# Gate rows broadcast in two parts instead of four, from a rolled loop on SyncE

## What was changed

The broadcast of a chunk is cut at experts 0-1 and 2-7 instead of 0-1, 2-3, 4-5, 6-7, so that a chunk has 4 issues of L280 instead of 8, with the same bytes. For chunks 2 and up SyncE waits once, ahead of the first part, for all 8 experts of chunk c-2 to be weighed, instead of ahead of each part for the experts up to the end of that part. VectorE waits for the gates at experts 0 and 2 only, through the same loop over `GATE_PARTS` in `weigh`. The Python loop over chunks 2 to 7 on SyncE becomes a hardware loop of three rounds with two chunks each, in which `c` is a register.

```diff
-GATE_PARTS = ((0, 2), (2, 4), (4, 6), (6, 8))
+GATE_PARTS = ((0, 2), (2, 8))
...
-        gbc_in = [[sem(f"gbc_in{s}{h}") for h in range(len(GATE_PARTS))] for s in range(2)]
+        gbc_in = [[sem(f"gbc_in{s}{h}") for h in range(2)] for s in range(2)]
...
                 if isinstance(c, int) and c < 2:
                     wait_alone(sp, (rows_out, 16 * (c + 1)))
                 else:
-                    wait_alone(sp, (rows_out, 16 * (c + 1)))
+                    wait_alone(sp, (rows_out, 16 * (c + 1)), (weighted, UNITS * (c - 1)))
                 for h, (first, last) in enumerate(GATE_PARTS):
-                    if c >= 2:
-                        wait_alone(sp, (weighted, UNITS * (c - 2) + last))
                     for r in range(2):
                         row = rows[ds(c, 1), :, :].rearrange("z (e r t) n -> (z r) e (t n)", e=EXPERTS, r=2)
                         sp.dma_start(gbc[r * CH:(r + 1) * CH, slot, first:last, :],
...
             spread_gates(1, 1)
-            for c in range(2, NCH):
-                spread_gates(c, c % 2)
-                store(c - 2)
+            with sp.Fori(0, (NCH - 2) // 2) as i:
+                for s in range(2):
+                    spread_gates(2 * i + s + 2, s)
+                    store(2 * i + s)
             store(NCH - 2)
```

## The computation

```python
t = _to_tokens(x)                       # 8192 tokens of 64 channels
n = _ln_t(t)
probs = jax.nn.softmax(n @ gate_w + gate_b)
top2_vals, top2_idx = jax.lax.top_k(probs, 2)
cw = zeros((N, 8)).at[arange(N)[:, None], top2_idx].add(top2_vals)
for e in range(8):
    h = jax.nn.gelu(n @ W1[e] + b1[e], approximate=False)
    acc = acc + cw[:, e, None] * (h @ W2[e] + b2[e])
x = _from_tokens(t + acc, x)
```

## Where the time went without the edit

| | |
|---|---|
| median of 3 executions | 195.29 us (195.12 to 196.03) |
| the profiled execution | 195.29 us, its span 193.5 us |
| TensorE busy | 166.3 us, 86% of the span |
| VectorE busy | 137.9 us, 71% |
| GpSimd busy | 127.8 us, 66% |
| ScalarE busy | 116.6 us, 60% |
| `gbc<-gate_rows` | 64 issues of 256.0 KB, median 5.5 us from issue to landing |

### Its profile

How to read it: one execution, slowest core, us unless ns; L and a number is a source line. 1 busy time by engine, 2 the same in 40 slices (tenths; PEclk the granted TensorE clock), 3 DMA queues, 4 the chain that set the end, 5 groups by cost and what they waited for, 6 DMA issues and landing times.

```text
span 193.5 us, 3933 instructions
## 1 busy us (share of the span) xinstructions
PE 166.3 (86%) x1214; PEld 84.4 (44%) x1214; DVE 137.9 (71%) x442; ACT 116.6 (60%) x153; POOL 127.8 (66%) x120
## 2 busy tenths in 40 slices
PE   2976259889974597997999999999999999999990
PEld 2974125546564343452443444444443444444420
DVE  0799999999788996885487486585684784344442
ACT  3365812446488284459866765775776767766640
POOL 7699125499991441646577776776677677777772
PEclk9999856999999579999999999999999999999999
DMA  5990000000000059498089289299299199298101
GB/s 165 334 131 0 3 0 2 2 2 0 3 0 0 3 129 224 105 240 189 7 204 229 67 215 225 60 223 227 77 237 225 51 231 212 71 227 200 56 0 54
DMA packets 16832, 22.39 MB, mean 116 GB/s; under 512 B 2856, under 2 KB 8624, under 8 KB 16816
## 3 DMA queue, kind: packets, MB, share of 16 engines
q1 hardware_dynamic: 16656, 22.04, 49.0%
q10 hardware_dynamic: 160, 0.15, 0.3%
HBM read 19.82 MB, written 2.36 MB: 115 GB/s over the span
## 4 chain that ended last, share of the span: by engine, by line
PE 55%; DVE 27%; ACT 7%; issue 5%; DMA 2%; POOLq 1%; POOL 1%; ACTq 0%; DVEq 0%
PE ps L1061 27%; PE ps L1078 26%; DVE xn L722 5%; DVE ssum L630 4%; DVE xn L642 3%; DMA cw<-in_conv_w 2%; DVE gbc L704 2%; ACT xn L459 2%; DVE gbc L709 1%; ACT hl L505 1%; DVE topi L802 1%; DVE gbc L714 1%; ACT work L431 1%; ACT xT L512 1%; PE ps L1030 1%
## 5 line engine op out<-in xcount | busy, mean ns | idle before, releaser
L412 POOL TENSOR_TENSOR x<-x,y_sb 128x512 f32 (+1 forms) x63 | 80.2, 1273 | 38.3 <-DVE y_sb L841 35.9
L558 ACT ACTIVATE work<-ps,bias_sb,w_back 128x1024 f32<-128x1024 f32 x64 | 76.8, 1204 | 36.1 <-PE ps L1061 36.0
L841 DVE SCALAR_TENSOR_TENSOR y_sb<-ps,bias_sb,gbc 128x512 f32<-128x512 f32 x64 | 48.0, 750 | 39.9 <-PE ps L1078 39.8
L1078 PE MATMUL ps<-work,w_sb 128*64 128x512 f32 x256 | 65.4, 592 | 0.1
L1061 PE MATMUL ps<-xT,w_hi 128*64 128x512 f16 x256 | 39.5, 389 | 1.1 <-ACT work L558 1.1
L1061 PE MATMUL ps<-xT,w_lo 128*64 128x512 f16 x256 | 38.8, 383 | 0.0
L1061 PEld LDWEIGHTS ps<-xT,w_hi 128*64 128x64 f16 x256 | 13.4, 111 | 33.5 <-issue 31.0
L1078 PEld LDWEIGHTS ps<-work,w_sb 128*64 128x64 f32 x256 | 17.9, 137 | 12.6 <-ACT work L558 0.9
L984 PE MATMUL ps<-qpad,cw_bd 128*128 128x512 bf16 x72 | 19.3, 416 | 2.1 <-POOL qpad L356 2.1
L1061 PEld LDWEIGHTS ps<-xT,w_lo 128*64 128x64 f16 x256 | 14.7, 112 | 13.7 <-issue 1.0
L356 POOL TENSOR_TENSOR qpad<-work,xn 128x512 bf16<-128x512 f32 (+1 forms) x8 | 11.1, 1385 | 8.7 <-DVE work L728 8.7
(11 more groups left out here) (113 smaller groups left out, 177.2 us busy)
## 6 DMA issues: line engine op xcount, KB each, us to landing
gbc<-gate_rows SPq DMA_DIRECT2D x64, 256.0 KB, 5.5
x_sb<-in_x SPq DMA_DIRECT2D x8, 256.0 KB, 5.1
out<-x SPq DMA_DIRECT2D x8, 256.0 KB, 6.7
w_raw<-in_W SPq DMA_DIRECT2D x2, 256.0 KB, 6.3
w_sb<-in_W SPq DMA_DIRECT2D x1, 256.0 KB
gate_rows<-gateT SPq DMA_DIRECT2D x8, 32.0 KB, 1.8
cw<-in_conv_w ACTq DMA_DIRECT2D x2, 72.0 KB, 3.9
w_raw<-in_gate_w SPq DMA_DIRECT2D x2, 2.0 KB, 6.6
```

What stands on the lines that cost most here:

```text
L412: pool.tensor_tensor(x2[:, ds(c * W, W)], x2[:, ds(c * W, W)], y_sb[:, u % H_RING, :], ALU.add).then_inc(added, 1)
L558: act.activation(h_sb[:, u % H_RING, :], bank(H + 2 * (u % 2), 2 * W), ACT.Gelu, bias=b1_sb[:, u:u + 1], scale=w_back[:, u:u + 1]).then_in ...
L841: dve.scalar_tensor_tensor(y_sb[:, u % H_RING, :], bank(Y + u % 2), b2_sb[:, u:u + 1], gbc[:, slot, u, :], ALU.add, ALU.mult).then_inc(wei ...
L1078: last = pe.matmul(ps[r * CH:(r + 1) * CH, (Y + u % 2) * W:(Y + u % 2 + 1) * W], w2_sb[:, u, :], h_sb[:, u % H_RING, r * W:(r + 1) * W], s ...
```

## Expected

The prediction took TensorE to bound the kernel where the change acts. It added 0 to 0.3 us to 195.29 us and forecast 195.3 us, between 194.7 and 196.1 us, with a chance of 0.85 for within 0.5%.

## Measured

The edit cost 0.55% of the run time.

The change makes the kernel slightly slower. The ratio to the kernel before is 1.0055 (95% interval 1.003 to 1.0082). The medians of all 20 runs of each are 197.49 us and 195.75 us. The runs scatter far more than before: 195.53 to 204.87 us, against 194.97 to 196.52 us. The ratio leaves out the runs more than 1.5% above their kernel's fastest, so it is smaller than the 1.009 of those medians. No trace was read of the longest ones. The profiled execution took 198.83 us, more than the median, with a span of 195.9 us, which is 2.4 us more than before.

What follows compares the result with a forecast made beforehand.

Steps and rivals of the forecast that it cites:

- TensorE bounds the experts, so only late gates can cost: In a 14 us stretch TensorE is busy 14.00 us, VectorE 9.67 us; only gates late enough to hold both up cost time.
- The merged wait is already met, and the rolled loop is off the path: On SyncE the last chunk's wait is met some 3.9 us early; removed issues, waits and unrolled code lie off the path.
- With the last chunk's broadcast issued at 166.65 us, everything lands by 179.9 us, before expert 2 at 181.32 us: Last chunk: last issue begins by about 171.9 us, longest landing 8.0 us, so gates precede expert 2 by at least 1.4 us.
- Chunk 0 is the tight place, but TensorE doesn't need it: Chunk 0: gates land at about 79.5 us, expert 2 is weighed at 79.79 us; VectorE may lose 0 to 0.5 us.
- The way named as the strongest to slower: Chunk 0's large transfers land some 3 us later, expert 2 stalls TensorE: about 197.3 us; chance 0.08 for over 0.5% slower.
- The coarser wait, experts 2 to 7 at once: VectorE weighs experts 2 and 3 only once the whole chunk's gates have landed; 0 to 0.5 us delay in chunk 0.

## Afterwards

### Why the prediction was wrong

The main cause: the transfers of 768 KB bring a chunk's gates later than the small ones did. They move in long runs into one half of the partitions, and where they queue behind the 256 KB ones, engines stand idle for a while (a mean DMA share of 0.76 over 4 us). With the two parts alone, without the rolled loop and the merged wait, the kernel took 196.51 us against 195.36 us (ratio 1.0049, interval 1.0018 to 1.008); the whole change has a ratio of 1.0055. With the same bytes in the same order and the same coarse wait, but 256 KB a transfer, it took 195.69 us (1.0009, interval 0.9993 to 1.0025), and with 384 KB 195.42 us against 195.48 us. Two things stay open: why engines stand idle there, and why the changed kernel has runs of up to 204.87 us, where the parts alone stayed within 198.4 us.

- **"TensorE bounds the experts, so only late gates can cost": right.** TensorE's matmuls still fill 56 us of the 56 us from 94 to 150 us, and most of the 2.4 us lost in the profiled run is its one wait for VectorE (0.9 us idle, 1.33 us of lag in all) and the end behind a late GpSimd (0.58 us).
- **"The merged wait is already met, and the rolled loop is off the path": right.** With the loop and the merged wait alone the kernel took 195.5 us (1.0004, interval 0.9983 to 1.0024), and in the changed kernel SyncE never waited for a weighing.
- **"With the last chunk's broadcast issued at 166.65 us, everything lands by 179.9 us, before expert 2 at 181.32 us": this step failed.** It took the landing times of the small transfers for the large ones, and it took the issue time as fixed. The issue came at 171.13 us, and expert 2 was weighed at 184.54 us, after a wait of 2.62 us. The rate fell from 231 to 184 GB/s in one stretch and to 154 GB/s in another. Before, the period of a chunk, 14.1 us, was nearly full already: for chunk 5 it took 13.5 us at most from the write at 136.50 us to the last transfer, ahead of 150 us. In the changed kernel the gates of the same chunk took 19.1 us, from the write at 136.90 us to the last landing at 156.03 us. So each batch delays the write of the next: from write to first broadcast 2.0 us in chunk 2, and 6.0 us in chunk 6.
- **"Chunk 0 is the tight place, but TensorE doesn't need it": right in kind, undersized, and not the only tight place.** VectorE waited 1.33 us there instead of 0 to 0.5 us, and TensorE lost nothing.
- **The way named as the strongest to slower was large transfers that land about 3 us later.** It is what happened, though the cost came in the later chunks rather than in chunk 0: the gates of chunk 5 landed some 6 us later than before (156.03 us against 150 us at most). The chance of 0.08 for over 0.5% slower was too small: the slack was counted for one batch, not for a queue that carries its delay into the next.
- **The coarser wait, experts 2 to 7 at once, was judged as the danger, rightly only in company.** With small transfers VectorE's coarse wait took 195.5 us (0.9994, interval 0.9977 to 1.0011). It turns late gates into a stall, but doesn't make them late.

On the half of the partitions: the Trainium skill, SBUF — State Buffer, section "Door 1: The DMA port swizzle", says that partitions 0 to 63 lie on 8 of the 16 ports that DMA writes through, and 64 to 127 on the other 8. From its 435 GB/s for all ports, half is an estimate of 218 GB/s. The traces agree in direction: 204 to 205 GB/s where six transfers of 256 KB went to the halves three at a time, 223 to 225 GB/s where the halves took turns. They don't show the ports themselves. The Trainium skill, DMA: Bandwidth & Descriptors, section "Rules for kernel authors", asks for 1 MiB or more per DMA for the highest bandwidth, over 128 partitions. These transfers cover 64 partitions and stay below 1 MiB, so the rule isn't put to the test. A step towards its size, from 256 to 768 KB, brought no gain here: the rate fell from 231 to 184 GB/s in one stretch.

### What to carry to other kernels

Merging transfers changes not only the number of issues but how the bytes lie in the queue: what runs next to what, in which partitions, and behind which small transfer. Where the DMA engines are busy through a batch, as here, let transfers to the two halves of the partitions take turns in small pieces (256 KB here), and be wary of a large one right behind small ones. When slack is counted for work that repeats, take the whole round (write, its landing, batch, store) against the period, as a batch that no longer fits delays the next one too.

### What the runs showed of the hardware

- Broadcasts of 2 x 64 partitions with the halves taking turns every 256 KB moved 223 to 231 GB/s; in runs of three such transfers per half it was 204 to 205 GB/s, at the same DMA share of 1.05 to 1.06.
- A 768 KB transfer behind two of 256 KB could leave the mean DMA share at 0.55 for 2 us or 0.76 for 4 us with everything issued. In front of them it didn't, in the one trace of that order. It varied from batch to batch, and both kernels in this order of transfers scattered more (195.53 to 204.87 us and 195.27 to 198.4 us, against 194.89 to 196.52 us for the kernel before).
- A write of 32 KB to DRAM behind a batch on the same queue landed in 3.8 us in the median instead of 1.8 us, and SyncE waited up to 5.1 us at a time for it.
